# Second layer's heads: order of the small links, VectorE instructions over adjoining banks, and two output banks

**Profiler page.** One profiled execution on the slowest core, in us unless ns is written; L12 is line 12 of the kernel. 1 busy time (PEld: TensorE's weight loads), 2 busy tenths in 40 slices (PEclk: granted clock), 3 DMA queues, 4 the chain that ended last, 5 costly groups with the idle time before them and its releaser, 6 DMA issues. The chain is left out here.

```text
span 579.7 us, 9772 instructions
## 1 busy us (share of the span) xinstructions
PE 522.0 (90%) x3430; PEld 495.8 (86%) x3430; DVE 382.7 (66%) x934; ACT 256.1 (44%) x531; POOL 226.5 (39%) x186
## 2 busy tenths in 40 slices
PE   5799878989999999999999699796687879999996
PEld 5799778989999999999999598585566778999995
DVE  1576748747666666665663966999764766466665
ACT  0347561335455445544651248754631255243432
POOL 1403102746557666765666023774432100021300
PEclk9899967989999999999999899989777799799999
DMA  8740001855566756755743340000202000000001
GB/s 340 258 204 1 2 0 31 320 173 172 180 225 216 276 196 236 253 222 199 246 169 94 97 150 2 0 2 1 75 1 75 1 0 2 2 0 1 2 0 62
DMA packets 22634, 65.03 MB, mean 112 GB/s; under 512 B 6432, under 2 KB 15008, under 8 KB 19776
## 3 DMA queue, kind: packets, MB, share of 16 engines
q1 hardware_dynamic: 20192, 59.55, 29.3%
q0 software_dynamic: 2400, 4.93, 2.5%
HBM read 55.50 MB, written 8.97 MB: 111 GB/s over the span
## 5 line engine op out<-in xcount | busy, mean ns | idle before, releaser
L726 POOL TENSOR_TENSOR w0l<-stage,w0h 128x768 fp32r<-128x768 f32 x34 | 62.5, 1839 | 81.4 <-ACT w0h L710 68.6
L683 PE MATMUL bank<-w0d,a0h 128*128 128x192 f32 x492 | 84.2, 329 | 1.3 <-DVE a0h L765 1.3
L683 PEld LDWEIGHTS bank<-w0d,a0h 128*128 128x128 f32 x492 | 80.8, 192 | 1.6 <-DVE a0h L765 1.6
L758 DVE TENSOR_SCALAR a0t<-bank 128x256 f32<-128x256 f32 (+1 forms) x114 | 50.8, 445 | 41.8 <-PE bank L663 41.5
L737 ACT ACTIVATE bank<-bank 128x256 f32<-128x256 f32 x96 | 35.3, 368 | 84.7 <-PE bank L663 80.7
L663 PE MATMUL bank<-XWh,w0h 128*128 128x256 f32 x192 | 56.1, 292 | 0.0
L663 PE MATMUL bank<-XWh,w0t 128*128 128x256 f32 x192 | 54.5, 284 | 0.0
L663 PE MATMUL bank<-XWh,w0l 128*128 128x256 f32 x192 | 53.9, 281 | 0.0
L663 PE MATMUL bank<-XWl,w0h 128*128 128x256 f32 x192 | 53.9, 281 | 0.0
L663 PE MATMUL bank<-XWl,w0t 128*128 128x256 f32 x192 | 53.9, 280 | 0.0
L446 PE MATMUL bank<-X,w1h 128*128 128x384 f32 x144 | 49.3, 343 | 2.2 <-DVE a1hf L601 2.2
(11 more groups left out here) (256 smaller groups left out, 1302.6 us busy)
## 6 DMA issues: line engine op xcount, KB each, us to landing
stage<-moe0w SPq DMA_DIRECT2D x18, 1536.0 KB, 7.4
w0d<-moe0d SPq DMA_DIRECT2D x18, 576.0 KB, 3.9
stage<-moe1w SPq DMA_DIRECT2D x4, 1056.0 KB, 5.1
marked_rows<-zero SPq DMA_DIRECT2D x4, 772.0 KB, 13.1
patch<-patches SPq DMA_DIRECT2D x4, 768.0 KB, 8.3
XR<-marked_rows SPq DMA_DIRECT2D x16, 192.0 KB, 3.6
G<-slots_out SPq DMA_DIRECT2D x6, 288.0 KB, 4.7
XR<-marked_rows SPq DMA_DIRECT2D x16, 65.0 KB, 3.9
```

Of the source, the lines that this page charges most:

```text
L683: last = nc.tensor.matmul(dst, A0["h"][qpar][:, fc, t * P:(t + 1) * P], W0[par]["down"][:, fc, :], start=(fc == these[0]), stop=(fc == the ...
L726: ins = engine.tensor_tensor(W0[par]["l"][:, mat, :], src, W0[par]["h"][:, mat, :].bitcast(F32), ALU.subtract)
L758: nc.vector.tensor_scalar(A0["t"][fc % 2][:, 0:width], bank[2 + fc % 2][:, 0:width], LIMIT, -LIMIT, ALU.min, ALU.max).then_inc(S0["clip_re ...
```

**Starting point.**

| what | value |
|---|---|
| kernel, median of 3 runs | 579.2 us (577.5 to 581.55) |
| profiled execution, its own time | 581.57 us |
| its span | 579.7 us |
| PE busy | 522.0 us (90%) |
| DVE busy | 382.7 us (66%) |
| ACT busy | 256.1 us (44%) |
| POOL busy | 226.5 us (39%) |
| mean granted TensorE clock | 0.943 of full speed |

**Task.**

```python
s_i = -jnp.sum(u * bar_u, axis=-1, keepdims=True) / np.float32(np.sqrt(d))   # bar_u from cumsum(u)
q = q / norm(q); k = k / norm(k)                                             # after the rotation
exp_s = jnp.exp(s_i - s_max)
E_t = jnp.cumsum(exp_s, axis=1)
P_t = jnp.cumsum(s_i, axis=1)
kv = jnp.einsum('blhd,blhe->blhde', k, v)
F_t = jnp.cumsum(exp_s[..., None] * kv, axis=1)
G_t = jnp.cumsum(s_i[..., None] * kv, axis=1)
H_t = jnp.cumsum(kv, axis=1)
M = alpha[..., None] * F_t + beta[..., None] * G_t + gamma[..., None] * H_t
out = jnp.einsum('blhd,blhde->blhe', q, M)
...
out = (out - mu) / jnp.sqrt(var + 1e-05)
return out.reshape(B, L, D) @ Wo.T
```

**Modification.** The links move to other groups (`CHAIN`, `CHAIN_IN`), and ScalarE's exponentials for batches 1 and 2 run in groups 1 and 5 instead of 2 and 6. The links use banks 6 and 7 throughout, the product with the values goes to banks 1 and 2, and the outputs alternate between banks 7 and 6. All eight banks are one tensor now, so that one VectorE instruction can read two of them: the masks of banks 4 and 5, and the scaling of both halves. The three parts are added by two additions in place of one reduction. VectorE's order within a group changes in two places (`head_variances` and `head_factors` behind `masks`, `head_means` ahead of the key factors), and TensorE's wait for the last `combine` moves behind the outputs 8 to 13. The rest of the diff is the declaration of the new tensor and of `CQ`.

```diff
@@ -93,19 +93,19 @@
 
 
 PAIRS = [(g, min(g + 2, GROUPS)) for g in range(0, GROUPS, 2)]
-CHAIN = [("us", 0), ("us", 1), ("st", 0), ("us", 2), ("et", 0), ("us", 3), ("cum", 0), ("st", 1), ("et", 1),
-         ("us", 4), ("cum", 1), ("us", 5), ("st", 2), ("et", 2), ("cum", 2)]
+CHAIN = [("us", 0), ("us", 1), ("st", 0), ("us", 2), ("et", 0), ("us", 3), ("cum", 0), ("st", 1), ("us", 4),
+         ("et", 1), ("us", 5), ("cum", 1), ("st", 2), ("et", 2), ("cum", 2)]
 CHAIN_AT = (0, 0, 0, 0, 1, 2, 2, 3, 4, 4, 7)
-CHAIN_IN = ((7,), (), (8,), (9,), (10, 11), (12,), (13,), (14,))
+CHAIN_IN = ((7,), (8,), (9, 10), (11,), (12,), (), (13,), (14,))
 SCORES = ((0, 0, 4, 3, 0), (0, 4, 6, 4, 0), (1, 0, 2, 4, 2), (1, 2, 6, 5, 0))
-CHAIN_BANK = [(6, 7)[i % 2] if i < CHAIN_AT[-1] else (1, 7)[i % 2] for i in range(len(CHAIN))]
+CHAIN_BANK = [(6, 7)[i % 2] if i < CHAIN_AT[-1] else (6, 7)[i % 2] for i in range(len(CHAIN))]
 VCOLS = 112
 BATCH_OF = [b for b, (g0, g1) in enumerate(BATCHES) for _ in range(g0, g1)]
 
 
 OUT_ORDER = [(k, n) for c in range(CH) for k, n in [("t", g) for g in range(*BATCHES[c])] +
              [("f", t) for t in range(3 * c, 3 * c + 3)]]
-OUT_BANKS = [7] * 7 + [(6, 7)[i % 2] for i in range(7, 20)]
+OUT_BANKS = [(7, 6)[i % 2] for i in range(20)]
 OUTPUT = [(k, n, OUT_BANKS[i], next((OUT_ORDER[j] for j in range(i - 1, -1, -1) if OUT_BANKS[j] == OUT_BANKS[i]),
                                     None)) for i, (k, n) in enumerate(OUT_ORDER)]
 OUT_AT = {8: (0, 1, 2), 9: (3, 4, 5), 10: (6,)}
@@ -153,7 +153,8 @@
         def sem(name):
             return ctx.enter_context(nc.semaphore(name))
 
-        bank = [ctx.enter_context(nc.psum_tensor(f"bank{i}", [P, 512], F32)) for i in range(8)]
+        psum = ctx.enter_context(nc.psum_tensor("psum", [P, 8, 512], F32))
+        bank = [psum[:, i, :] for i in range(8)]
 
 
         H = sb("H", [P, TILES, D])
@@ -270,7 +271,7 @@
                     t=sb(f"w1t{b}", [P, 2, F1], F32R, r1b),
                     d=sb(f"d1{b}", [P, MOE1.fc, 2, D], F32R, r1b)))
             CK = [sb(f"CK{b}", [GW, 2, 2, HEADS], F32, r1b) for b in range(2)]
-            CQ = [sb(f"CQ{b}", [GW, 3, 2, HEADS], F32, r1b) for b in range(2)]
+            CQ = [sb(f"CQ{b}", [GW, 2, HEADS, 3], F32, r1b) for b in range(2)]
             nrm = [sb(f"nrm{b}", [GW, 2, 2 * HEADS], F32, r1b) for b in range(2)]
             rn = [sb(f"rn{b}", [GW, 2, 2 * HEADS], F32, r1b) for b in range(2)]
         with ExitStack() as s:
@@ -1083,7 +1084,7 @@
                 pe.wait_ge(l1_Tc, (HH + 1) * (g + 1))
                 for half, c0, c1, b, at in SCORES:
                     if g and at == 0:
-                        pe.wait_ge(l1_Am, 3 * (g - 1) + b - 2)
+                        pe.wait_ge(l1_Am, 2 * (g - 1) + min(b - 2, 2))
                     last = nc.tensor.matmul(bank[b][0:GW, at * GW:(at + c1 - c0) * GW], kT1[g % 2][:, half, :],
                                             qT1[g % 2][:, half, c0:c1, :].rearrange("p c q -> p (c q)"),
                                             start=True, stop=True)
@@ -1093,16 +1094,16 @@
             def head_O(g):
                 pe.wait_ge(l1_vw, g // 2 + 1)
                 if g:
-                    pe.wait_ge(l1_ow, 2 * g)
+                    pe.wait_ge(l1_ow, g)
                 else:
                     pe.wait_ge(l1_read, CHAIN_AT[-1])
                 for h in range(HEADS):
                     if h % 4 == 0:
-                        pe.wait_ge(l1_Am, 3 * g + h // 4 + 1)
+                        pe.wait_ge(l1_Am, 2 * g + min(h // 4 + 1, 2))
                     at = (g % 2 * HEADS + h) * 3 * HD
                     n = min(VCOLS, 2 * HEADS * 3 * HD - at)
                     last = nc.tensor.matmul(
-                        bank[(2, 6)[h // HH]][0:GW, h % HH * 3 * HD:h % HH * 3 * HD + n], AT[g % 2][:, h, :],
+                        bank[1 + h // HH][0:GW, h % HH * 3 * HD:h % HH * 3 * HD + n], AT[g % 2][:, h, :],
                         VW[g // 2 % 2][:].rearrange("p g h i d -> p (g h i d)")[:, at:at + n], start=True, stop=True)
                     if h % HH == HH - 1:
                         last.then_inc(l1_O, 1)
@@ -1110,8 +1111,8 @@
             def head_out(i):
 
                 kind, n, b, used = OUTPUT[i]
-                if i == 0:
-                    pe.wait_ge(l1_read, len(CHAIN))
+                if i < 2:
+                    pe.wait_ge(l1_read, len(CHAIN) - 1 + i)
                 if used is not None:
                     pe.wait_ge({"t": l1_oTc, "f": l1_h}[used[0]], used[1] + 1)
                 if kind == "t":
@@ -1149,9 +1150,9 @@
             head_O(GROUPS - 1)
             transposes(3, 0)
             head_out(7)
-            pe.wait_ge(l1_Oc, GROUPS)
             for i in range(8, 14):
                 head_out(i)
+            pe.wait_ge(l1_Oc, GROUPS)
 
             def turn_1():
                 transposes(3, 1)
@@ -1397,12 +1398,12 @@
                 if g + 1 < GROUPS:
                     head_copies(g + 1)
                 out_copies(outs)
+                if g in (1, 5):
+                    exps(g // 5 + 1)
                 if g in (5, 9):
                     centred_squares(g // 4 - 1)
                 if g in (6, 10):
                     head_deviations(g // 4 - 1)
-                if g in (2, 6):
-                    exps(g // 5 + 1)
                 j = g // 2 + 1 + g % 2
                 if j < len(PAIRS) and (g == 0 or j >= 2):
                     (squares if g % 2 else roots)(j)
@@ -1974,34 +1975,36 @@
                 n, o = g1 - g0, j % 2
                 dve.wait_ge(l1_read, CHAIN.index(("cum", BATCH_OF[g0])) + 1)
                 for i in range(3):
-                    own.step(nc.vector.tensor_tensor(CQ[o][:, i, 0:n, :], CO[:, i, g0:g1, :], rn[o][:, 0:n, 0:HEADS],
+                    own.step(nc.vector.tensor_tensor(CQ[o][:, 0:n, :, i], CO[:, i, g0:g1, :], rn[o][:, 0:n, 0:HEADS],
                                                      ALU.mult))
                 own.settle()
 
             def combine(g):
 
                 w = OW[g % 2]
-                for k in range(HALVES):
-                    dve.wait_ge(l1_O, 2 * g + k + 1)
-                    nc.vector.tensor_tensor(
-                        w[:, k * HH:(k + 1) * HH],
-                        bank[(2, 6)[k]][0:GW, 0:HH * 3 * HD].rearrange("p (h i d) -> p h i d", i=3, d=HD),
-                        CQ[g // 2 % 2][:, :, g % 2, k * HH:(k + 1) * HH].rearrange("p i h -> p h i").unsqueeze(
-                            3).to_broadcast([GW, HH, 3, HD]), ALU.mult).then_inc(l1_ow, 1)
-                dve.wait_ge(l1_ow, 2 * g + 2)
-                nc.vector.tensor_reduce(gw(QK[:, g:g + 1, 2 * D:3 * D])[:, 0], w[:].rearrange("p h i d -> p h d i"),
-                                        AX.X, ALU.add).then_inc(l1_Oc, 1)
+                dve.wait_ge(l1_O, 2 * g + 2)
+                nc.vector.tensor_tensor(
+                    w[:].rearrange("p (k h) i d -> p k (h i) d", k=HALVES),
+                    psum[0:GW, 1:3, 0:HH * 3 * HD].rearrange("p k (e d) -> p k e d", d=HD),
+                    CQ[g // 2 % 2][:, g % 2].rearrange("p h i -> p (h i)").rearrange(
+                        "p (k e) -> p k e", k=HALVES).unsqueeze(3).to_broadcast([GW, HALVES, HH * 3, HD]),
+                    ALU.mult).then_inc(l1_ow, 1)
+                dve.wait_ge(l1_ow, g + 1)
+                total = gw(QK[:, g:g + 1, 2 * D:3 * D])[:, 0]
+                own.link(nc.vector.tensor_tensor(total, w[:, :, 0, :], w[:, :, 1, :], ALU.add))
+                nc.vector.tensor_tensor(total, total, w[:, :, 2, :], ALU.add).then_inc(l1_Oc, 1)
 
             def masks(g):
 
                 if g >= 2:
                     dve.wait_ge(l1_O, 2 * (g - 1))
-                for k in range(3):
-                    dve.wait_ge(l1_A, 3 * g + k + 1)
+                for k0, k1 in ((0, 1), (1, 3)):
+                    dve.wait_ge(l1_A, 3 * g + k1)
                     nc.vector.tensor_tensor(
-                        AT[g % 2][:, 4 * k:4 * k + 4, :], bank[3 + k][0:GW, 0:4 * GW].rearrange(
-                            "p (h q) -> p h q", q=GW),
-                        tri.unsqueeze(1).to_broadcast([GW, 4, GW]), ALU.mult).then_inc(l1_Am, 1)
+                        AT[g % 2][:, 4 * k0:4 * k1, :].rearrange("p (k h) q -> p k h q", k=k1 - k0),
+                        psum[0:GW, 3 + k0:3 + k1, 0:4 * GW].rearrange("p k (h q) -> p k h q", q=GW),
+                        tri.unsqueeze(1).unsqueeze(1).to_broadcast([GW, k1 - k0, 4, GW]),
+                        ALU.mult).then_inc(l1_Am, 1)
 
             def head_means(b):
                 g0, g1 = BATCHES[b]
@@ -2042,17 +2045,19 @@
             key_factors(0)
             for g in range(GROUPS):
                 j = g // 2 + 1
+                masks(g)
                 if g in (6, 10):
                     head_variances(g // 4 - 1)
                 if g == 7:
                     head_factors(0)
-                masks(g)
                 if g and g % 2 == 0 and j < len(PAIRS):
```

(4 more changed lines are left out.)

**Predicted.** It took VectorE to bound the first half of the second layer's heads and the engines' order the second. Waits 7.5, VectorE 2, links -1.5 and clock 1 made 9 us, shaded to 8: 571 us, range 565 to 577.

**Effect.** Run time went down by 1.1%.

| | before | changed |
|---|---|---|
| median, 9 runs each | 580.34 us | 572.96 us |
| lowest to highest | 575.99 to 581.55 | 571.1 to 577.2 |
| ratio to before, 95% interval | | 0.9886 (0.9859 to 0.9912) |
| profiled execution, its own time; its span | 581.57; 579.7 us | 573.21; 571.4 us |
| mean granted TensorE clock | 0.943 | 0.946 |

The kernel became about 1.1% faster, 7.4 us by the medians.

What follows compares the result with a forecast made beforehand.

Steps and rivals of the forecast that it cites:

- 7.5 us from waits: TensorE in the second layer's heads: three waits of 13.5 us, 11.4 without the full part, two thirds of it gained.
- 2 from VectorE's shorter work: VectorE's groups in the heads: 4 us less work, about half in the full part, so 2 us come through.
- -1.5 for links on a full VectorE: Heads, where VectorE is full already: links that move forward add to full steps, -1.5 us.
- both waits, 4.4 and 2.8 us: TensorE: first output transpose waits 4.4 us for the last link, output products 2.8 us for VectorE's add.
- its two thirds: TensorE's waits in the heads: two thirds of 11.4 us counted as gain, as new waits will stand behind the old.
- the clock term: TensorE from 417 to 430 us: clock of 0.74 loses about 2 us of work, fewer pauses bring 1 us back.
- the 6.3 us wait for the exponentials: TensorE's transposes wait 6.3 us for ScalarE, which now computes a group earlier; 2.1 near 377 us bring nothing.
- two additions of perhaps 270: VectorE in each of 11 groups: a reduction of 804 ns becomes two additions of perhaps 270 ns.
- The strongest rival: Heads: merged mask frees banks only together, 0.6 us per group, 6.6 over 11, 583 us; slower by over 1%: 0.06.

**Why the prediction was right, and where it was not.**

The prediction was 571 us, range 565 to 577, made of 7.5 us from waits, 2 from VectorE's shorter work, 1 from the clock and -1.5 for links on a full VectorE, shaded to 8. Measured were 572.96 us against 580.34, ratio 0.9886 (0.9859 to 0.9912), 7.4 us less. The total was right, but its terms were not: one that was too small and one of the wrong sign stood against each other, and that they nearly cancelled was luck.

**The main cause is in TensorE's output steps.** With the bank and wait changes alone the kernel took 570.95 us against 580.57 (ratio 0.9841, 0.9803 to 0.9879), all of the gain and more. They hold two parts that count. The first output transpose waits only for the link ahead of the last: that alone gave 576.33 against 580.4 us (0.9933, 0.9897 to 0.9969). The second bank for the outputs, with the old wait, gave 574.78 against 579.85 us (0.990, 0.9862 to 0.9938); that run also moved the wait for the last `combine`, which by the traces is worth 0.1 us. The prediction named both waits, 4.4 and 2.8 us, and by its two thirds counted 4.8 us for them; the clock term added 1. Against these 5.8 us stand 9.6 measured. The steps were the right ones, their size was not.

**What was missed is what stands behind a wait.** In the traces TensorE's products run in the order of the program. The 4.4 us at the output transpose held back group 8's scores too, and behind the wait they ran in 4.53 us, at a granted clock of 0.50, instead of 2.35. With the bank and wait changes, and with the relaxed wait alone, group 8's scores ended 7 us sooner. Of the wait itself 2.0 us came back behind the scores, so 2.4 us of waiting and 2.2 us of slow scores went. With the relaxed wait alone the following values product then ran at 0.50 and took 1.4 us more than before, and the kernel kept 4.1 us. At the second output bank it was the same: 1.5 us of waits and 1.3 us of slow output products behind them went in the trace, for which the prediction had counted 1.9. The terms that were mis-sized are therefore that of the output waits and the clock's, "I count 1 back": on group 8's eight score products alone the clock cost 2.2 us.

**The links and exponentials: the right mechanism, with little left of it.** The prediction counted the 6.3 us wait for the exponentials less 2.1, by two thirds, 2.8 us, and took 1.5 off. The wait did fall to nothing. With the order alone the kernel took 577.17 us against 580.57 (0.9947, 0.9919 to 0.9976), a gain of 3.4 us; on top of the bank changes it was about 1 us (569.82 against 570.95), within the noise. TensorE's wait for the masks rose from 1.9 to 5.0 us with the order alone. The longest, 4.0 us, ends at 390.8 us, and ahead of it VectorE works without a pause at the link with the coefficients (385.2 to 390.0 us) and comes to the masks only then. In the kernel before that link ran a group later, and TensorE waited 1.5 and 0.8 us there. VectorE had no room for it: from 384 to 400 us it worked 15.45 of 16 us already. In the changed kernel one such wait, 3.65 us, stands ahead of a batch of scores that then takes 4.63 us:

```profile
394.70 4.63 PE L1088 MATMUL psum<-XB 96*108 96x432 f32 x8 [3.65 <-DVE AT L2003]
```

**VectorE's instructions: the wrong sign.** The prediction took 4 us off VectorE's work and let 2 come through: "two additions of perhaps 270". They took 587 and 384 ns on the mean, and the reduction 804. With the reduction put back and nothing else the changed kernel took 568.98 us, ratio 0.9805 (0.9779 to 0.9832), against 0.9886 and, in a second measurement, 0.9897 for the change as it is. By the medians the additions cost 4 to 5.5 us. The estimate assumed that 192 elements cost in proportion, and saw only VectorE; an addition of two tensors took 0.36 us with GpSimd idle and up to 1.17 us beside it. At 0.36 us each, the eleven pairs would have taken 7.9 us where the reductions took 8.8; they took 10.7. Merging the masks and the scaling saved 0.3 us a group of busy time and nothing in the total that the runs can tell: with and without it 568.98 and 569.82 us.

**The strongest rival** said that a merged mask frees its banks late and costs 0.6 us in each group. With order and banks as changed and VectorE's instructions of before, TensorE's wait for masks was 5.1 us, and with the merged ones and the reduction 4.8. The merging does not make that wait: with the order alone and no merging it was 5.0.

**What stays open.** The additions' busy time is 1.9 us more than the reduction's, and they cost 4 us or more. From the first score to the next stage's last transposes the two traces of the change take 109.8 and 112.0 us, and 108.0 with the reduction back, so 1.8 to 4.0 us lie in the heads. One of these microseconds is seen: the two additions that took 1.17 + 0.64 us beside GpSimd, where a reduction takes 0.80, stand ahead of VectorE's work for the next normalisation, and the transposes there wait 3.4 us for VectorE in both traces of the change and 2.5 with the reduction back. The rest was not traced to an instruction. Part of it may lie ahead of the heads: in the two traces of the change as it is the first score begins at 362.5 and 360.8 us, in the seven other traces, before included, at 358.3 to 360.3, though the code ahead of it is the same.

**What to carry to other kernels.**

A wait on an engine that works in order can cost more than its own length: look at what stands next in the list and how long it took after the wait. Then look for the part of the wait that comes back at the next step. Where a result must go through one buffer that another engine has to empty, a second buffer can be worth more than the wait in the table: here about 3 us in the trace for 1.5 us of waits. Before a one-input VectorE instruction is replaced by two-input ones, look at what GpSimd does in the same microseconds, and take the price of the new instruction from a row that ran beside it.

**What the runs showed of the hardware.**

TensorE's clock fell behind short waits and stayed down for whole batches of products. The eight score products of a group took 2.35 us where the granted clock was 1.00 (2.4 GHz). Behind the wait of 4.38 us, in which TensorE did next to nothing, they took 4.53 us, nearly twice as long, at a granted clock of 0.50 (1.2 GHz). This one effect, 2.2 us, was half as large as the wait that came before it. A wait of 2.02 us was followed by a values product at 0.50 (4.56 us) in one trace and at 1.00 (2.41 us) in another.

An addition of 108x192 fp32 elements with both inputs in SBUF took 0.36 us, or up to 1.17 us beside GpSimd, while a reduction of 108x576 elements to 108x192 held to 0.80 us in every group. One VectorE instruction over two adjoining banks took 753 ns for what two took 904 ns for (2 x 452), and 1047 ns for two masks of 599 ns each: 0.15 us saved by each merged pair.
